# Attention scores in runs of three, three and two pairs over two steps, with the values in quarters

## What was changed

Two steps are now one unit with three runs of pairs instead of four: pairs 0, 1, 2; then pair 3 and pairs 0, 1 of the next step; then its pairs 2 and 3. The value products behind them cover 384, 384 and 256 columns. The group comes between the second run's values and the third run, and its places in the ring, ScalarE's part of it and VectorE's order move with it.

```diff
 VSLOTS = 3
 RING = 4
 EXPS = 3
-HALF = S // 2
+TURNS = 5
 AHEAD = 2
 SLOTS = 5
 EARLY = 2
...
             for n, kt in () if ahead else BETWEEN[qt]:
                 self.group(n, kt)
         for n in range(self.last):
-            for kt in range(QT):
-                if n + AHEAD < self.last:
-                    self.put([("max", n + AHEAD, kt, j) for j in range(J)])
+            for kt in range(0, QT, 2):
+                ahead = n + AHEAD < self.last
+                self.put([("max", n + AHEAD, kt, j) for j in range(J) if ahead])
+                self.put([("max", n + AHEAD, kt + 1, j) for j in range(2) if ahead])
                 self.group(n, kt)
+                self.put([("max", n + AHEAD, kt + 1, j) for j in range(2, J) if ahead])
         for n in range(self.last, self.last + 8):
             self.both(n)
...
                 nc.tensor.matmul(scp[x % EXPS][:, :], k4[parts(j), n % SLOTS, j // 2, kt * P:(kt + 1) * P],
                                  q4[parts(j), n % SLOTS, j // 2, :], start=True, stop=True).then_inc(s.scores, 1)
-            def weigh(n, kt, half):
-                if half == 0:
-                    pe.wait_ge(s.probs, (n * QT + kt + 1) * J)
+            def weigh(step, first, count):
+                n, kt = step // QT, step % QT
+                if first == 0:
+                    pe.wait_ge(s.probs, (step + 1) * J)
                     if kt == 0:
                         wait(pe, s.out_copied, n)
                     if kt == 0 and n % G == 0:
                         released(pe, "v", n // G)
-                q = slice(half * HALF, (half + 1) * HALF)
+                q = slice(first * P, (first + count) * P)
                 for j in range(J):
                     ins = nc.tensor.matmul(outp[32 * j:32 * j + V1, q], v4[:, n // G % VSLOTS, kt, n % G, j, :], prob[:, kt, j, q],
-                                           start=(kt == 0 and half == 0), stop=(kt == QT - 1 and half == 1))
-                if half == 1:
+                                           start=(kt == 0 and first == 0), stop=(kt == QT - 1 and first + count == QT))
+                if first + count == QT:
                     ins.then_inc(s.pv, 1)
             def turn_out(n):
...
                 for j in range(J):
                     max_score(n, qt, j)
-            def step(n, kt):
+            def pair(n, kt, i):
                 m = n + AHEAD
-                if kt == 0:
+                if kt == 0 and i == 0:
                     pe.wait_ge(s.max_rows[n % SLOTS], 32 * (n // SLOTS + 1))
                     if m < last:
                         loaded(m)
-                for half in range(2):
-                    for i, j in enumerate((2 * half + 1, 2 * half)):
-                        if half == 1:
-                            score(n, kt, j)
-                        if m < last:
-                            max_score(m, kt, 2 * half + i)
-                        if half == 0:
-                            score(n, kt, j)
-                    if kt:
-                        weigh(n, kt - 1, half)
-                    elif n:
-                        weigh(n - 1, QT - 1, half)
+                if i >= 2:
+                    score(n, kt, i ^ 1)
+                if m < last:
+                    max_score(m, kt, i)
+                if i < 2:
+                    score(n, kt, i ^ 1)
+            def two_steps(n, kt):
+                step = QT * n + kt
+                for i in range(3):
+                    pair(n, kt, i)
+                if step:
+                    weigh(step - 2, 2, 2)
+                    weigh(step - 1, 0, 1)
+                pair(n, kt, 3)
+                for i in range(2):
+                    pair(n, kt + 1, i)
+                if step:
+                    weigh(step - 1, 1, 3)
                 group(n, kt)
+                for i in range(2, J):
+                    pair(n, kt + 1, i)
+                weigh(step, 0, 2)
             def opening():
                 if label == 0:
...
                     for n, kt in () if label else BETWEEN[qt]:
                         group(n, kt)
                 for n in range(last):
-                    for kt in range(QT):
-                        step(n, kt)
-                for half in range(2):
-                    weigh(last - 1, QT - 1, half)
+                    for kt in range(0, QT, 2):
+                        two_steps(n, kt)
+                weigh(QT * last - 2, 2, 2)
+                weigh(QT * last - 1, 0, QT)
             def tail():
                 for length, slots in TAIL:
...
                             act.wait_ge(s.scores, x + 1)
                             nc.scalar.activation(prob[:, kt, j ^ 1, :], scp[x % EXPS][:, :], ACT.Exp,
                                                  scale=SCALE).then_inc(s.probs, 1)
-                        if kt == 0 and n:
-                            copy_out(n - 1)
-                        group(n, kt)
+                            if x % (2 * J) == TURNS:
+                                if kt == 1 and n:
+                                    copy_out(n - 1)
+                                group(n, kt - 1)
                 copy_out(last - 1)
             def tail():
...
                 all_maxima(1)
                 split_max(1)
                 for n in range(last):
-                    for kt in range(QT):
-                        if n + AHEAD < last:
-                            take_max(n + AHEAD, kt, 0)
-                            take_max(n + AHEAD, kt, 1)
-                            if kt == QT - 1:
-                                split_max(n + AHEAD)
+                    for kt in range(0, QT, 2):
+                        ahead = n + AHEAD < last
+                        for k, half in ((kt, 0), (kt, 1), (kt + 1, 0)) if ahead else ():
+                            take_max(n + AHEAD, k, half)
                         group(n, kt)
                         norms(n, kt)
                         choices(n, kt)
+                        if ahead:
+                            take_max(n + AHEAD, kt + 1, 1)
+                            if kt + 2 == QT:
+                                split_max(n + AHEAD)
+                        norms(n, kt + 1)
+                        choices(n, kt + 1)
                     if n == last - 2:
                         table(0)
                 for i in range(2):
```

## The program it belongs to

```python
q, k, v = heads(x @ w_q), heads(x @ w_k), heads(x @ w_v)     # 16 heads of 8
scores = jnp.einsum('bhqd,bhkd->bhqk', q, k) * scale
attn = jax.nn.softmax(scores, axis=-1)
out = jnp.einsum('bhqk,bhkd->bhqd', attn, v)
...
one_hot = jax.nn.one_hot(jnp.argmax(logits, axis=-1), E)     # one of 8 experts per token
```

## The kernel as it stood

| | |
|---|---|
| time, median of three runs (lowest to highest) | 1584.42 us (1583.28 to 1585.36) |
| the profiled execution's own time | 1580.39 us |
| its span | 1578.7 us |
| TensorE busy (matmul) | 1410.8 us, 89% |
| VectorE busy | 1187.7 us, 75% |
| ScalarE busy | 1124.9 us, 71% |
| mean granted TensorE clock | 0.961 |

### One profiled run, no edit

The page is one execution under the profiler, slowest core; times in us unless marked ns, Lnnn a source line. Parts: engine busy times, 40 slices in busy tenths (PEclk is TensorE's granted clock), DMA queues, the critical chain, the costliest instruction groups (busy, mean ns, idle before and its releaser), DMA issues.

```text
span 1578.7 us, 35538 instructions
## 1 busy us (share of the span) xinstructions
PE 1410.8 (89%) x12228; PEld 688.9 (44%) x12228; DVE 1187.7 (75%) x1945; ACT 1124.9 (71%) x2148; POOL 640.2 (41%) x972
## 2 busy tenths in 40 slices
PE   2899999999998886999999999999999999998795
PEld 1333333334338874333333333333333343335795
DVE  6788888888854354888888888888888888893442
ACT  1478887787774552778888887888888877777363
POOL 2422344551226556334544453133235444213653
PEclk7699999999998997899999999999999999999998
DMA  4434433433111326333332333332333333211243
GB/s 123 100 100 116 108 104 101 130 97 84 43 28 51 95 57 160 86 86 92 93 79 66 99 97 98 92 80 68 90 93 87 79 86 99 61 34 41 58 121 104
DMA packets 101423, 137.60 MB, mean 87 GB/s; under 512 B 29664, under 2 KB 72032, under 8 KB 101248
## 3 DMA queue, kind: packets, MB, share of 16 engines
q1 hardware_dynamic: 70864, 85.82, 19.4%
q0 software_dynamic: 24000, 45.04, 11.7%
q10 hardware_dynamic: 6384, 4.47, 1.0%
HBM read 79.05 MB, written 53.51 MB: 84 GB/s over the span
## 4 chain that ended last, share of the span: by engine, by line
PE 59%; DVE 27%; issue 6%; SPq 2%; DMA 2%; another core or an unknown queue 1%; ACT 1%; POOL 0%; ACTq 0%; DVEq 0%; POOLq 0%
DVE maxima L1209 23%; PE banks L850 15%; PE banks L838 12%; PE banks L822 11%; PE banks L1562 4%; PE banks L1553 4%; PE banks L877 3%; PE banks L859 3%; SPq L463 1%; PE banks L903 1%; PE banks L884 1%; DVE stats L1286 1%; DVE split L1217 1%; PE banks L1546 1%
## 5 line engine op out<-in xcount | busy, mean ns | idle before, releaser
L1209 DVE TENSOR_REDUCE maxima<-banks 128x2 f32<-128x1024 f32 x768 | 923.9, 1222 | 175.9 <-PE banks L822 170.8
L1180 ACT ACTIVATE work<-banks 128x512 f32<-128x512 f32 x1536 | 829.5, 597 | 151.5 <-PE banks L838 136.7
L822 PE MATMUL banks<-K,Q 64*128 64x512 f32 x1536 | 573.2, 463 | 54.4 <-DVE maxima L1209 35.2
L838 PE MATMUL banks<-Q,K 64*128 64x512 f32 x1536 | 569.5, 452 | 5.3 <-ACT work L1180 4.6
L850 PE MATMUL banks<-work,V 128*9 128x256 f32 x6144 | 477.7, 383 | 2.4 <-issue 1.6
L822 PEld LDWEIGHTS banks<-K,Q 64*128 64x128 f32 x1536 | 230.0, 190 | 213.1 <-DVE maxima L1209 121.5
L838 PEld LDWEIGHTS banks<-Q,K 64*128 64x128 f32 x1536 | 229.9, 186 | 187.9 <-issue 156.7
L850 PEld LDWEIGHTS banks<-work,V 128*9 128x9 f32 x6144 | 91.5, 88 | 277.2 <-issue 208.5
L714 POOL TENSOR_TENSOR lo<-full,hi 128x512 fp32r<-128x512 f32 x42 | 53.7, 1279 | 231.0 <-ACT hi L1058 120.4
L1562 PE MATMUL banks<-w,work 128*128 x736 | 105.7, 290 | 24.9 <-ACT work L1596 22.0
L1562 PEld LDWEIGHTS banks<-w,work 128*128 128x128 f32 x736 | 96.2, 204 | 27.3 <-issue 27.1
(11 more groups left out here) (188 smaller groups left out, 1335.9 us busy)
## 6 DMA issues: line engine op xcount, KB each, us to landing
Q<-q_scratch SPq DMA_DIRECT2D x188, 128.0 KB, 2.6
K<-k_scratch SPq DMA_DIRECT2D x376, 64.0 KB, 2.5
Q<-zero_rows SPq DMA_DIRECT2D x182, 64.0 KB, 2.3
q_scratch<-hi POOLq DMA_DIRECT2D x42, 256.0 KB, 4.4
q_scratch<-lo POOLq DMA_DIRECT2D x42, 256.0 KB, 6.5
k_scratch<-hi POOLq DMA_DIRECT2D x21, 256.0 KB, 4.6
k_scratch<-lo POOLq DMA_DIRECT2D x21, 256.0 KB, 6.5
work<-sorted_x SPq DMA_DIRECT2D x76, 66.0 KB
```

Source lines behind the costliest of these rows:

```text
L822: fill(nc.tensor.matmul(bank, q4[parts(j), n % SLOTS, j // 2, qt * P:(qt + 1) * P], k4[parts(j), n % SLOTS, j // 2, :], start=True, stop=T ...
L838: nc.tensor.matmul(scp[x % EXPS][:, :], k4[parts(j), n % SLOTS, j // 2, kt * P:(kt + 1) * P], q4[parts(j), n % SLOTS, j // 2, :], start=Tr ...
L1180: nc.scalar.activation(prob[:, kt, j ^ 1, :], scp[x % EXPS][:, :], ACT.Exp, scale=SCALE).then_inc(s.probs, 1)
L1209: nc.vector.tensor_reduce(c.maxima[:, at:at + 9:8], c.banks[:, k * S:(k + 2) * S].rearrange("p (m n) -> p m n", m=2), AX.X, ALU.max).then_ ...
```

## Timing with the edit

Run time went up by 3.5%.

The changed kernel takes 1637.79 us (median of 8 runs, 1634.61 to 1640.61) against 1583.54 us for the kernel before (8 runs, 1579.58 to 1585.36): a ratio of 1.0347, 95% interval 1.0332 to 1.0362. It is 54 us slower.

What follows compares the result with a forecast made beforehand. The prediction took a closed chain through VectorE's reductions to set the pace: 6.52 us against 6.01 for two steps, 0.5 us for each of 184 units, about 93 us added to 1584.42. It gave 1675 us, 1615 to 1712 in 8 of 10 cases.

Steps and rivals of the forecast that it cites:

- the chain: Closed loop through VectorE's reductions and the ring of four banks: 6.52 us for two steps, against TensorE's 5.66.
- the third pair needs D's bank: On TensorE, the next run's third pair waits until reduction D releases its bank; release 0.1 us, at most 0.19.
- the sum: Links of two steps in order: 0.1, 0.44, 0.76, 0.62, 1.22, 1.22, 0.1, 0.84, 1.22, together 6.52 us.
- its partner stands behind the values, so B can't start: Third pair's partner follows that run's values on TensorE, delaying B: pair 0.44, values 0.76, partner to reduction 0.62 us.
- About the same through the group instead of C: D also needs the group; the way through it was put at about the same 6.52 us as through C.
- The size, 0.5 us a unit and 93 us in all: 0.5 us more than 6.01 for each two steps, 184 units: about 93 us added to 1584.42.
- TensorE is nearly full before: Before the change, TensorE needs 6.01 us for two steps with a group and waits for VectorE only 14.1 in 700.
- TensorE's own sum, 4.49 instead of 4.84: TensorE's runs and values for two steps, without the group, were to take 0.35 us less with three runs.
- The other side, 1520 us with TensorE alone at the pace: If reductions stay ahead, 184 x 0.35 = 64 us go, ending at 1520 us; chance of faster 0.12.

## Afterwards

### Why the prediction was right on the chain and too high by 37 us

The main cause of the 54 us is a closed chain. Call the four reductions of a unit of two steps A to D; each takes the two banks of a couple of maximum products, and B's couple is now split over two runs. D frees the bank that the third pair of TensorE's next run needs; the values of that run stand between this pair's product and its partner, which B also needs; and B, C and the group come before the products that the next D waits for. For two steps this chain was forecast at 6.52 us. It measured 6.51 in a unit with a group of 1.15 us, and 6.67 on average in the second stream, where the units of the kernel before took 6.36. Three runs with other edits bear it out. With D cut in two, so that the bank comes free 1.25 us after the start of the run of two instead of 2.10, the changed kernel took 1578.46 us, no more than before the change. With the group moved behind the third run it took 1568.62. With every reduction shortened from 1.22 to 0.69 us it took 1496.96, below the kernel before with the same edit (1509.02).

- **The link "the third pair needs D's bank".** Right: in one unit D ended at 890.13 and the product started at 890.18, and the median of the second stream's units is the same 0.05 us. That is half of the 0.1 that the sum had for this release.
- **The link "its partner stands behind the values, so B can't start".** Right: 1.20 us from the third maximum to its partner (median of the second stream's units; 0.44 + 0.76 in the sum), 0.64 more to the reduction (0.62 in the sum).
- **"About the same through the group instead of C."** The way is real but longer than said. Behind the group with the turned maxima the third run mostly starts as soon as C is done (0.05 us behind its end, the median of 61 units of the second stream). The group with the turned outputs starts 0.06 us behind B's end, takes about 1.45 us, and sets the third run 0.39 behind C's end (medians). The sum had 0.1 for this link; it measured 0.24 on average. With the group moved behind the third run the loss was gone, so the run of three and the group's place are both needed.
- **The size, 0.5 us a unit and 93 us in all.** This step failed. The sum set the chain's 6.52 against one unit of 6.01 of the kernel before and multiplied by 184. The units before are 6.36 to 6.43 us long on average, those after 6.67 to 6.74, so 0.31 a unit, and 0.31 x 184 = 57 us. Of the 0.2 us between forecast and measurement, 0.35 is the unit taken as typical of before (6.36 less 6.01), and 0.15 runs the other way (6.67 less 6.52), nearly all of it in the link through the group. The 19 units of the second stream in which VectorE had over 1.4 us of other work even gained (6.84 us before, 6.75 after, medians); that this work fell into time in which VectorE now stands anyway is a reading, not tried.
- **"TensorE is nearly full before", and sets the pace there.** This step failed as well. With the reductions shortened the kernel before fell by 73 us, to 1509.02 from 1581.73 measured beside it. In the second stream its units of 6.05 us went to 5.51 (medians), while those of 6.30 stayed. The first kind has a group that takes 0.65 us when nothing holds it up, so that TensorE's own sum is 4.84 + 0.65 = 5.49: before the change, too, these units were paced by the reductions. The unit that the prediction had read, with a group of 1.17 us and a sum of 6.01, did not stand for them. The waits of 14.1 us in 700 did not show it, as TensorE's busy time does not show its standing.
- **TensorE's own sum, 4.49 instead of 4.84.** Nearly right: the shortest segments give 2 x 0.89 + 2 x 0.77 + 0.66 + 0.55 = 4.53, so 0.31 less a unit. Three pairs take 0.89 us where two take 0.66, so a run costs some 0.2 us beside its pairs (an estimate from these two). The Trainium skill, "TensorEngine Tiling (Array Packing)", section "Key Properties", says that a change of the tiling mode drains the engine; that fits this cost, but no run here shows that the drain is what causes it.
- **The other side, 1520 us with TensorE alone at the pace.** It did not come, and with VectorE's part cut short only 12 of its 64 us did: three scores in a run then wait for ScalarE, 59.6 us of waits in 600 against 15.9 in the kernel before with the same edit. That the three score banks take the rest of the saving is read from those waits and was not tried by itself.

The two errors of the size partly cancel: with the chain at its measured 6.67 against the same 6.01 the sum would have come to 121 us instead of 93. That much of the agreement is luck.

### What to carry to other kernels

A switch saved on the busiest engine is worth its time only if nothing else closes a loop with it: follow one buffer through the ring, from its release to its next release, over all engines, and add up the links before and after. Where a reduction takes two buffers at once, watch for a couple of products that is split over two runs; here it cost nothing once the last reduction took its two buffers one by one. The Trainium skill, "Perfetto Trace Analysis", section "Optimizing Scalar/DVE Operations", says of engines that are not full but hold up others that "breaking up instructions may allow work to be completed sooner"; here VectorE was 72% busy, and breaking up one reduction in four took back 59 us.

### What was not expected

The kernel before, 89% busy on TensorE by the page and with 2% of waits of its maximum products for VectorE in the view of waits, gained 4.4% from shorter reductions on VectorE. And the changed kernel with the group moved behind the third run gained 0.75% on the kernel before, so some of the saved switch seems to be had if the chain is open. With the cut reduction it gained 0.26%, but a cut reduction gave the kernel before 0.42%, so that run does not show it.
